# Handing the scaling of an interleaved layer norm from VectorE to GpSimd, by way of a copy on ScalarE

**Profiler page.** One profiled execution on the slowest core, in us unless ns is written; L12 is line 12 of the kernel. 1 busy time (PEld: TensorE's weight loads), 2 busy tenths in 40 slices (PEclk: granted clock), 3 DMA queues, 4 the chain that ended last, 5 costly groups with the idle time before them and its releaser, 6 DMA issues.

```text
span 1381.8 us, 25002 instructions
## 1 busy us (share of the span) xinstructions
PE 1220.4 (88%) x8358; PEld 730.6 (53%) x8358; DVE 924.6 (67%) x1940; ACT 578.2 (42%) x1111; POOL 131.6 (10%) x134
## 2 busy tenths in 40 slices
PE   5665999999999787887888779999999998999996
PEld 4662444544445565665555534444454455556654
DVE  4888666666665377777787666666666645777775
ACT  3332332233332555555655222333223326766762
POOL 4000000000000023323323310000000000000000
PEclk9887999999999899999999789999999998999997
DMA  9756444444443324355342295444444420223312
GB/s 159 155 112 222 127 126 127 133 133 129 127 125 90 47 51 115 116 141 141 90 125 48 68 306 134 132 128 122 130 133 131 130 57 0 95 94 141 141 48 94
DMA packets 141542, 163.07 MB, mean 118 GB/s; under 512 B 67536, under 2 KB 133328, under 8 KB 137504
## 3 DMA queue, kind: packets, MB, share of 16 engines
q1 hardware_dynamic: 140400, 161.80, 42.2%
q10 hardware_dynamic: 1072, 0.35, 0.2%
HBM read 135.94 MB, written 26.18 MB: 117 GB/s over the span
## 4 chain that ended last, share of the span: by engine, by line
issue 42%; PE 36%; DVE 13%; ACT 4%; POOL 3%; DMA 2%; DVEq 0%; SPq 0%; POOLq 0%; ACTq 0%
PE ps L638 18%; PE ps L693 3%; PE ps L623 3%; PE ps L784 3%; PE ps L616 3%; POOL rstd L550 2%; DVE zs L1101 2%; PE ps L719 2%; PE ps L834 2%; DMA xball<-x 2%; DVE var L1193 2%; DVE sg L1071 2%; PE ps L824 1%; DVE xball L1219 1%; DVE zs L1205 1%
## 5 line engine op out<-in xcount | busy, mean ns | idle before, releaser
L910 ACT ACTIVATE zs<-ps 127x448 f32 (+1 forms) x128 | 120.5, 941 | 430.6 <-PE ps L638 430.6
L638 PE MATMUL ps<-xs,tabs 128*128 128x432 f16 (+3 forms) x1344 | 251.8, 343 | 3.3 <-DVE xs L1152 3.2
L638 PE MATMUL ps<-xs,mb 128*128 128x432 f16 (+3 forms) x1344 | 249.7, 342 | 0.0
L1148 DVE CAST xs<-xs 128x448 f16<-128x448 f32 x128 | 50.4, 393 | 213.5 <-ACT xs L904 213.5
L638 PEld LDWEIGHTS ps<-xs,tabs 128*128 128x128 f16 x1344 | 126.7, 98 | 125.4 <-issue 18.3
L638 PEld LDWEIGHTS ps<-xs,mb 128*128 128x128 f16 x1344 | 126.4, 98 | 119.9 <-issue 21.4
L1132 DVE TENSOR_TENSOR xs<-zs,xs 128x448 f16<-128x448 f16 (+1 forms) x128 | 118.6, 927 | 19.4 <-DVE xs L1129 12.0
L719 PE MATMUL ps<-sg,mixT 128*128 128x448 f32 x224 | 110.2, 575 | 20.4 <-DVE ps L1226 17.4
L1149 DVE TENSOR_REDUCE xsum<-xs 128x448 f32 (+1 forms) x128 | 115.2, 900 | 0.0
L784 PE MATMUL ps<-xball,ftb 128*128 128x448 f32 x224 | 101.6, 580 | 14.3 <-DVE ftb L1290 9.5
L550 POOL TENSOR_TENSOR rstd<-var,k 128x8 f32<-128x8 f32 x56 | 94.2, 1681 | 155.3 <-DVE var L1196 155.3
(11 more groups left out here) (151 smaller groups left out, 1542.0 us busy)
## 6 DMA issues: line engine op xcount, KB each, us to landing
xball<-x SPq DMA_DIRECT2D x20, 1568.0 KB, 8.9
tabs<-tabm_dram SPq DMA_DIRECT2D x64, 448.0 KB, 3.5
mb<-tabm_dram SPq DMA_DIRECT2D x64, 448.0 KB, 3.8
y<-xball SPq DMA_DIRECT2D x15, 1568.0 KB, 5.3
tabs<-tab_dram SPq DMA_DIRECT2D x64, 168.0 KB
mb<-tab_dram SPq DMA_DIRECT2D x64, 168.0 KB
xs<-x SPq DMA_DIRECT2D x8, 896.0 KB, 6.4
xs<-x SPq DMA_DIRECT2D x8, 672.0 KB, 5.4
```

The lines of the kernel that those rows point to most:

```text
L638: mm = nc.tensor.matmul(bank[:, cols(lo, hi)], tm[j][:, a, o:o + P], x2h[:, j % 2, b, cols(lo + d, hi + d)], start=(n_ == 0), stop=(n_ == ...
L910: nc.scalar.activation(channel(c)[0:VALID, :], ps[0:VALID, 2 + j % 2, 0:COLS], ACT.Copy).then_inc(conv_kept, 1)
```

**Starting point.**

| what | value |
|---|---|
| median of 3 runs | 1384.4 us (1384.24 to 1384.93) |
| profiled execution | 1383.67 us, span 1381.8 us |
| busy over the span | PE 88%, PEld 53%, DVE 67%, ACT 42%, POOL 10% |
| 40 us within the interleaved stage (600 to 640 us) | PE 32.41, DVE 29.85, ACT 22.72, POOL 12.26 us busy, granted clock 0.96 |
| one step of it, from L1345 at 590.91 us to L1345 at 631.89 us | 40.98 us |

**Computes.**

```python
# layer 0
mu, var = x.mean(axis=1), x.var(axis=1)              # over the channels, at each pixel
x1 = (x - mu) * rsqrt(var + EPS) * ln_g + ln_b
x2 = silu(dw_conv3x3(x1))
s  = dw_conv5x5(x2) + dw_conv7x7_dilated2(x2) + dw_conv1x9(x2) + dw_conv7x1(x2)
s  = s * sigmoid(x2.mean(axis=(2, 3)) @ w_gate.T)
m  = group_norm(w_mix @ s, 8 groups) * gn_g + gn_b
x  = x + 0.1 * (s + alpha * silu(m))
# layer 1: attention between channels, 8 heads of 8 channels
q, k, v = std_weight(qkv_w) @ x + qkv_b
q, k = l2_normalize(q), l2_normalize(k)              # over the pixels
attn = softmax(q @ k.T * temperature)
out = x + std_weight(proj_w) @ (attn @ v) + proj_b
```

**Patch.** ScalarE, after squaring a centred group, also copies it from PSUM to `zs` (`zc_ready`). GpSimd, after the power, multiplies `zs` in place by the scale. VectorE's `normalise_next` is gone. TensorE waits for ScalarE's copy, and no longer for the normalised result, before it writes a bank again. The mask over the pixels is no longer multiplied in; the pad columns of `xs` are zero. The calls of sums, squares, centring and the small attention stages stand in other places of the step.

```diff
-SQ_SLOT = {1: 0, 5: 2}
+SQ_SLOT = {2: 0, 4: 2}
# GpSimd
                     nc.gpsimd.tensor_tensor(out=rstd1[:, n % 2, :], in0=var1[:, n % 2, :], in1=minus_half(2 * GRP),
                                             op=ALU.pow).then_inc(rstd1_ready, 1)
+                    pool.wait_ge(rstd1_ready, n + 1)
+                    pool.wait_ge(zc_ready, n + 1)
+                    z = z_out(p, slot)
+                    scale = rstd1[0:VALID, n % 2, :].rearrange("p (r b) -> p r b", b=2)
+                    nc.gpsimd.tensor_tensor(out=z, in0=z, in1=scale.unsqueeze(3).to_broadcast([VALID, GRP, 2, C]),
+                                            op=ALU.mult).then_inc(z_ready, 1)
# TensorE
-                            pe.wait_ge(z_ready, (PAIRS + i - 1) * GROUPS + slot - 1)
+                            pe.wait_ge(zc_ready, mo - 1)
...
-                        if back and g in (0, 3, 4):
-                            attention({0: 0, 3: 4, 4: 5}[g])
-                        if g in (1, 3, 5):
-                            centre_next(g // 2)
+                        if back and g in (4, 5):
+                            attention(g)
                         if front and g:
                             mix(g - 1)
-                        if back and g == 1:
-                            attention(2)
+                        if g in (2, 4, 6):
+                            centre_next(g // 2 - 1)
+                        if back and g in (1, 2):
+                            attention({1: 0, 2: 2}[g])
# ScalarE
-                        nc.scalar.activation(sq[:, mo % 2, :], ps[:, ONE_BANKS[mo % 2], :], ACT.Square).then_inc(sq_ready, 1)
+                        bank = ps[:, ONE_BANKS[mo % 2], :]
+                        nc.scalar.activation(sq[:, mo % 2, :], bank, ACT.Square).then_inc(sq_ready, 1)
+                        nc.scalar.activation(z_out(i - 1, slot).rearrange("p r b c -> p r (b c)"),
+                                             bank[0:VALID, :].rearrange("p (r n) -> p r n", r=GRP), ACT.Copy).then_inc(zc_ready, 1)
...
-                        if back and g == 4:
+                        if back and g == 5:
                             act.wait_ge(max_ready, prev + 1)
...
+                        if front and g:
+                            keep_mix(g - 1)
+                        if g in (2, 4, 6):
+                            square_next(g // 2 - 1)
                         if back and g == GROUPS - 1:
                             act.wait_ge(wpa_ready, prev + 1)
                             nc.scalar.activation(wpa[:, :], small[:, S_WPA:S_WPA + C], ACT.Copy).then_inc(wpa_kept, 1)
-                        if front and g:
-                            keep_mix(g - 1)
-                        if g in (1, 3, 5):
-                            square_next(g // 2)
...
                         if front and g >= ahead:
                             keep_yT(g - ahead)
-                        if g in (5, 6):
-                            square_next(g - 1)
                         if front:
                             silu3(g)
+                        if g == 5:
+                            square_next(4)
                     for g in range(GROUPS - ahead, GROUPS):
                         if front:
                             keep_yT(g)
-                        if g == 5:
-                            square_next(6)
+                        if g in (3, 5):
+                            square_next(5 + (g == 5))
# VectorE
-                        if h + 1 == HALVES or not back:
+                        if h + 1 == HALVES or (i - 1) * GROUPS + slot < 0:
                             return
...
+                        if mo >= 2:
+                            dve.wait_ge(rstd1_ready, mo - 1)
...
-                    def normalise_next(slot):
-                        ...
-                        dve.wait_ge(rstd1_ready, mo + 1)
-                        v.scalar_tensor_tensor(out=z_out(i - 1, slot), ...).then_inc(z_ready, 1)
...
                     if back:
                         attention(0)
-                        attention(1)
+                    sums_next(-1)
                     for g in range(GROUPS):
-                        if back and 1 <= g <= 5:
-                            attention(g + 1)
+                        if back and g:
+                            attention(g)
                         if front:
                             skip(g)
                             if g in SQ_SLOT:
                                 mix_square(SQ_SLOT[g])
-                        if g in (2, 4, 6):
+                        if g in (3, 5):
                             sums_next(g // 2 - 1)
-                        if g in (3, 5):
-                            normalise_next(g // 2 - 1)
...
-                    normalise_next(2)
...
-                        sums_next(3)
+                        sums_next(2)
...
-                        if g == 3:
-                            normalise_next(3)
+                        if g == 2:
+                            sums_next(3)
+                    if front:
+                        skip_sum(GROUPS - 2)
                     sums_next(4)
                     if front:
-                        skip_sum(GROUPS - 2)
-                    normalise_next(4)
-                    if front:
                         skip_sum(GROUPS - 1)
-                    for slot in (5, 6):
-                        sums_next(slot)
-                        normalise_next(slot)
+                    sums_next(5)
+                    if not front:
+                        sums_next(6)
```

More of the change, by code:

```diff
@@ L228, in conv_attention_kernel @@
         xs_in = [sem(f"xs_in{part}") for part in range(2)]
+        zc_ready = sem("zc_ready")
         var1_ready = sem("var1_ready")
@@ L343, in z_out @@
         def z_out(n, g):
-            return zs[0:VALID, GRP * g:GRP * g + GRP, bass.ds(2 * n, 2), :]
+            b = slice(2 * n, 2 * n + 2) if isinstance(n, int) else bass.ds(2 * n, 2)
+            return zs[0:VALID, GRP * g:GRP * g + GRP, b, :]
         def settle(eng):
@@ L1197, in sums_next @@
                                         ALU.add).then_inc(var1_ready, 1)
-                    def normalise_next(slot):
-                        if h + 1 == HALVES or not back:
-                            return
-                        mo = (i - 1) * GROUPS + slot
-                        dve.wait_ge(rstd1_ready, mo + 1)
[L1204 to L1209, removed]
                     def skip(g):
```

**Estimate beforehand.** No engine fills an interleaved step; the order of the lists bounds it. About 2 + 2 us gained less 1 us for copies is 3 us a step, 7 x 3 = 21 us, giving 1363 us, range 1350 to 1377.

**After the run.** The kernel needs nearly the same time, 0.15% more.

The changed kernel takes 1386.57 us (median of 20 runs, 1384.13 to 1388.63) against 1384.62 us (20 runs, 1382.91 to 1386.09) before. The ratio is 1.0015 with a 95% interval of 1.0008 to 1.0022: slower by 0.15%. It lies outside the forecast range, on the side of no gain.

A forecast was written before the change was run, and what follows sets the result against it.

The forecast's parts named there:

- GpSimd's power and product: GpSimd in each slot: product of about 1.1 us beside a 1.7 us power, some 20 us a step, off the path.
- it acts there only: Interleaved stage, about 300 us of the span: seven steps of 40.98 us and a last one without a new pair.
- The strongest other side of the forecast: ScalarE bounds the mix groups, later attention stages add 0.5 us a step: 1389 us; slower was given 0.06.
- 3 us a step net: Interleaved steps: two gains of about 2 us each, less 1 us for ScalarE's copies; 7 x 3 = 21 us.
- The 2 us at the start of the attention: Interleaved step, start of the attention: about 2 us gained on the path by removing VectorE's normalisations and their waits.
- The 2 us at the last silu and sum: Interleaved step, last silu and sum of y: about 2 us gained on the path by removing VectorE's normalisations and waits.
- The last step: Last interleaved step, without a new pair: gives about nothing, since GpSimd's slower product ends it.
- The strongest rival: Mix groups: each ScalarE copy delays a gate or keep in full, 29 us against 28 gained; slower was given 0.06.
- The product itself: GpSimd's product in each slot: about 1.1 us, from 2.17 ns an element times 512.

**Why the prediction was wrong.**

The forecast was 1363 us, a gain of 21 us. The kernel took 1386.57 us, 0.15% more than the 1384.62 before.

- **The main cause: a small operation left out of the count queued behind the new work.** The forecast said that GpSimd's power and product lie off the path. GpSimd also makes the power of the group norm, on which the whole second part of a step hangs. In its list slot 2, the third of the seven groups normalised in a step, stands ahead of it, and the change moved VectorE's sum of slot 2 behind the group norm's input. So the group norm waited for slot 2's sum, a 1.63 us power and a 1.04 us product: 3.38 us of standstill of VectorE in each of seven steps, 23.7 us, and the stretch from the statistics to the result of the group norm went from 3.03 to 6.99 us. With the group norm's power alone put ahead of slot 2 on GpSimd the kernel took 1359.92 us, 26.7 less. About 0.8 us a step of that goes with TensorE's clock: behind a standstill of 4.17 us the granted clock was 0.52, and with the power first it was 1.00 there, and the last gram product ended 16.23 us into the step in place of 17.05. The diff shows that VectorE's call moved and GpSimd's stayed; laying the two lists side by side would have told it.
- **The change does not act in the interleaved stage alone.** The forecast said that it acts there only, and counted nothing for the second half. The attention stages and the squares were moved in code that both halves run. In the second half the chain of attention starts one group later and TensorE waits 1.15 us for the softmax ahead of the last mix; the mean step went from 27.28 to 28.29 us, 7.1 us over seven steps. An estimate from the single steps: about 3 of the 7.1 us come with two stretches at the lower clock (steps of 28.41 to 28.78 us), the rest is the order itself (27.81 us against 27.14). With the old places of the attention in that half alone, the kernel took 1377.78 us and the step 27.14 us, without such a stretch. The strongest other side of the forecast had 0.5 us a step for a later attention, but in the interleaved stage.
- **The gain of the rest came near in sum, in part by luck, and was wrong in its parts.** Forecast were 3 us a step net; measured were 4.04 us up to the statistics of the group norm (37.95 to 33.91 us). The 2 us at the start of the attention came: its first copy started 2.0 us after the last gram product before (607.41 to 609.42 us) and right behind it after (607.49 to 607.52 us). The 2 us at the last silu and sum did not: that sum started 1.15 us earlier within the step (10.99 to 9.84 us from its start), but the last gram product ended 0.55 us later (16.50 to 17.05 us). Part of this was the low clock behind the group norm. With the group norm's power put first the sum started at 9.17 us and the gram product ended at 16.23, so even then only 0.27 us of the 2 came. A square and a copy on ScalarE stand ahead of the last transposed group; that they hold it up was not tested. From the gram product to the statistics it took 16.86 us in place of 21.45, and this holds a gain that the forecast had not in it: before, a stretch at a granted clock of 0.50 lay there in each step, at the end of TensorE's wait for the copy of the gram matrix, and after none did. Its price by itself is not shown; in the kernel with the power first, the two steps that had one ahead of the group norm took 1.5 and 1.9 us longer than the others.
- **The last step was put at about nothing.** From the last group norm of the first half to the first cast of the second half's stage two it took 52.16 us before and 50.09 after: it gave 2.1 us.
- **ScalarE did not become the bound.** The strongest rival priced the copies at 29 us. They cost 33.3 us of ScalarE's time, and with them all in place the kernel with the group norm's power first and the second half's attention at its old places took 1351.73 us.
- **The product itself** was put at 1.1 us and took 1.04 to 1.46. Left out of the kernel in which the group norm's power stands first, it gave back 4.9 us (1359.92 to 1355.01), which the forecast had as nothing.

That work taken off VectorE shortens a step was right: with both orders mended the kernel is 33.6 us faster than the 1385.29 of the kernel before beside it. That GpSimd's share lies off the path was not. What the forecast lacked was a check of every call that the diff moved against each list in which it stands.

**What to carry to other kernels.**

Work given to an engine that is mostly idle is off the path only if nothing short and urgent stands behind it in that engine's list: go through every small instruction there, and ask in what order its inputs now become ready. When a call is moved on one engine, move its partner on the other engines too, or the consumer waits for an input that it does not need. A standstill of TensorE can cost more than its own length, as here its clock was low behind it; look at the granted clock after the longest waits. And if a loop body serves two stages, count the change in both, also in the one that it was not meant for.

**What the runs showed of the hardware.**

VectorE and GpSimd held each other up, which the forecast had not in it. The kernel after, in one step:

```profile
610.78 1.04 POOL L558 TENSOR_TENSOR zs<-zs,rstd 127x512 f32<-127x512 f32 x1
610.84 1.13 DVE L1250 TENSOR_TENSOR pn<-pn,wqkT 128x128 f32<-128x128 f32 x1
```

A VectorE product of 128x128 with both inputs in SBUF takes 0.29 us elsewhere. Started 0.06 us after GpSimd's product it took 1.13 us and ended 0.15 us after it; with the GpSimd product left out it was at 0.29 us in every execution. The other way round, GpSimd's product took 1.46 us in place of 1.04 at 595.05 us: a VectorE sum with two SBUF inputs (L1351) had started at 594.93 us and ran its usual 0.67 us. The Trainium skill, in "SBUF — State Buffer", section "Who interferes with whom", says that the pair of SBUF ports which VectorE shares with GpSimd is an exclusive lock, and that a VectorE instruction with two SBUF inputs contends with a GpSimd instruction that reads SBUF. The trace agrees: VectorE's product did not slow down in proportion, it ended behind GpSimd's, and of the pair at 595 us the one that started first kept its time.

The time of a GpSimd instruction went by its operation more than by its size: the power -0.5 of 128x8 took 1.63 us, that of 128x1 0.56 us, and the product of 127x512 1.04 us.

TensorE's clock fell to its lower level (1.2 of 2.4 GHz) once in each interleaved step of the kernel before and of the kernel after, and what TensorE had done just before differed: a wait of 2.15 us for the copy of the gram matrix before, a standstill of 4.17 us around the group norm after. The same four products took 3.35 us at the lower level and 1.77 us at the full one. With the group norm's power first, the clock fell in two of six steps, each time behind waits of 1.15 and 0.59 us that the other four steps have too (one at 608.01 us); why it fell in those two alone is not shown.
